# GpSimd makes one block's B product of a selective scan, and fillers stand around a gate's matmuls

## The chip, the cores and the metric

The kernel runs on the 8 cores of one Trainium2 chip. Every core runs the same program on its own data, without exchange between cores. Each core has five engines that work side by side, each through its own list in order: TensorE (PE, matmuls; its weight loads are shown as PEld), VectorE (DVE), ScalarE (ACT), GpSimd (POOL) and SyncE (SP, which issues transfers). They wait for each other by counting semaphores. The metric is device time in microseconds (us) of the slowest core, as a median over runs.

## The reference, cut to what matters

```python
x = x + gnn(layernorm(x), adj)            # relu(D^-1/2 (adj+I) D^-1/2 x W^T + b), 2048 x 256
x = x + ffn(layernorm(x))

def ffn(inputs):                          # L = 2048 rows, 256 wide, D_IN = 512, N = 16, 8 experts
    x1 = mamba_block(rmsnorm(inputs)) + inputs
    return moe(rmsnorm(x1)) + x1

def selective_scan(u, delta, A, Bm, Cm, Dp):
    dA  = delta * A                       # A = -exp(A_log), 16 states per channel
    dBu = delta * u * Bm                  # the B product
    dA_cs = exp(reverse_cumsum(shift(dA)))
    x = cumsum(dBu * dA_cs) / (dA_cs + 1e-12)
    return (x * Cm).sum(states) + u * Dp

def moe(x):                               # every row goes through all 8 experts
    g = softmax(x @ W_gate)               # the gate: 8 logits a row
    h = silu(x @ W1[e] + b1[e]);  o = h @ W2[e] + b2[e]
    return sum_e g[e] * o[e]
```

## The kernel before

Rows are cut into 8 blocks of 256. A core computes all blocks of the graph layer and of the scan, since the scan's state runs through all of them, but only its own block, the last one in its order (`OWN` = 7), goes through the gate and the experts. The "last block but one" is block `OWN - 1` = 6. Channels lie on partitions, 4 groups (`CI`) of 128, with the 256 rows of a block along the free side, so a whole block is a 128x1024 operand.

The order on each engine is written out by hand, as one list for each engine, and nothing is scheduled later. For each block b: ScalarE makes softplus in three passes (`abs_dt`, `exp_dt`, `log_dt`), VectorE makes `delta(b)` from it (`make_delta`), GpSimd makes `du(b)` = delta * u (L596 for blocks 0 to 5, L642 for block 6, L652 for block 7), TensorE spreads row 0 of B over the partitions into PSUM (`first_b`, L887), and `bu0` = du * B feeds VectorE's scan of the first state (`first_state`, L1454). The B product itself is made in two ways. For blocks 0 to 5, ScalarE copies the B row to SBUF (`keep_b0`, L1153, into `b0_rows`) and GpSimd multiplies (`make_input`, L601). For blocks 6 and 7, VectorE multiplies straight out of PSUM (`make_bu0`, L1445).

The other 15 states decay so fast that only the last 32 or 8 rows of the own block count for them, if a test says so: VectorE makes `rsum`, a reversed running sum of delta (L1534), GpSimd multiplies a few of its columns by A (`decays`, L656 and L658), VectorE takes their maximum (`worst`, L1542), TensorE turns it (L958), ScalarE writes it as `flag` (L1241), and VectorE and ScalarE branch on it. In VectorE's list the maximum stands ahead of the scan of block 6, then come the B product of block 7 and the scan of block 7.

GpSimd's list around this is: `du(6)` (L642), the products of gate and C for the late rows (L646 and L647, which wait for ScalarE's copy `late_kept`), one column (L651), `du(7)` (L652), al1 and al (L653, L654), `decays`, tl1 and tl (L662, L663), bul1 and bul (L666, L667), then the "end products" that this text speaks of: tl1 and tl times cg (L670, L671, after ScalarE's `tl_tanh`) and `th0` times `gc` (L674, after ScalarE's `th0_raised`).

TensorE's list around it is: the first half of the output projection (L947, part `gs`), the B row of block 7 (`first_b(OWN)`, L887), L958, 23 fillers (`keep_clock`, L882: matmuls of a unit matrix whose result nobody reads), the second half of the projection (L947, part `a_own`, which waits for VectorE's `yg_made`), 9 fillers, the transposes of the normed rows (L973), the gate's logits (L1015) and the experts' matmuls (L64), which from there to the end leave TensorE hardly any idle time.

Of the kernel before, what the change touches and what calls it, by code (L numbers as in the profile page):

```python
# [10 lines left out]
ALU = mybir.AluOpType  # L11
ACT = mybir.ActivationFunctionType
# [3 lines left out]
P = 128  # L16
# [3 lines left out]
BL = L // NCORES  # L20
NB = L // BL
TB = BL // P
OWN = NB - 1
CD = D // P
CI = DI // P
# [58 lines left out]
def build_program(force_general=False):  # L84
# [21 lines left out]
    with ctx:  # L106
# [5 lines left out]
        def sem(name):  # L112
            return ctx.enter_context(nc.semaphore(name))
# [9 lines left out]
        def delta(b):  # L123
            return arena[b][:, 0:CI, :]

        def du(b):
            return arena[b][:, CI:2 * CI, :]
# [26 lines left out]
        def view(at, *dims):  # L154
            v = shared[:, at:at + math.prod(dims)]
            if len(dims) == 2:
                v = v.rearrange("p (a b) -> p a b", a=dims[0])
            elif len(dims) == 3:
                v = v.rearrange("p (a b c) -> p a b c", a=dims[0], b=dims[1])
            return v  # L160
# [17 lines left out]
        b0_rows = (view(7696, BL), view(3600, BL))  # L178
# [22 lines left out]
        gc = zw_flat[:, 2 * LF + CI * BL:2 * LF + 2 * CI * BL].rearrange("p (m l) -> p m l", m=CI)  # L201
# [15 lines left out]
        def over_x(at, *dims):  # L217
            v = x_flat[:, at:at + math.prod(dims)]
            return v.rearrange("p (a b) -> p a b", a=dims[0])

        rsum = over_x(0, CI, BL)
        th0 = over_x(1024, CI, BL)
# [68 lines left out]
        def bank4(at):  # L291
            return ps[:, at:at + 2, :].rearrange("p a (b l) -> p (a b) l", b=2)
# [4 lines left out]
        def dt_bank(b):  # L297
            return I_ if b == OWN - 1 else DT_
# [6 lines left out]
        def soft_of(b):  # L305
            return over_x(0, CI, BL) if b == OWN else sp

        def input_of(b):
            return {OWN - 2: over_x(0, CI, BL), OWN: sp}.get(b, bu0)
# [66 lines left out]
        b0_kept = sem("b0_kept")  # L376
# [5 lines left out]
        du_made = sem("du_made")  # L382
        b0_done = sem("b0_done")
        bu0_made = sem("bu0_made")
        a0_made = sem("a0_made")
        scanned0 = sem("scanned0")
# [4 lines left out]
        th0_raised = sem("th0_raised")  # L391
        th0_gated = sem("th0_gated")
        decays_made = sem("decays_made")
        gs_made = sem("gs_made")
        gc_made = sem("gc_made")
# [7 lines left out]
        th0_made = sem("th0_made")  # L403
# [38 lines left out]
        def late1(v):  # L442
            return v[:, :, BL - LATE1:BL]

        def late(v):
            return v[:, :, BL - LATE:BL].unsqueeze(1).broadcast_to([P, NL, CI, LATE])
# [52 lines left out]
        def _(pool):  # L499
# [123 lines left out]
            def of_late1(i):  # L623
                return bc_late1[:, i:i + 1, :].broadcast_to([P, CI, LATE1])

            def of_late(i):
                return bc_late[:, i].unsqueeze(2).broadcast_to([P, NL, CI, LATE])
# [12 lines left out]
            pool.wait_ge(delta_made, CI * OWN)  # L640
            pool.wait_ge(late_spread, 3)
            pool.tensor_tensor(du(OWN - 1), delta(OWN - 1), u_buf[:, (OWN - 1) % 2], ALU.mult).then_inc(du_made, 1)  # L642

            pool.wait_ge(gate_made, CI)
            pool.wait_ge(late_kept, 1)
# [19 lines left out]
            pool.wait_ge(du_made, NB)  # L665
            pool.tensor_tensor(bul1, late1(du(OWN)), of_late1(0), ALU.mult).then_inc(bul_made, 1)  # L666
            pool.tensor_tensor(bul, late(du(OWN)), of_late(0), ALU.mult).then_inc(bul_made, 1)  # L667
            pool.wait_ge(tl_tanh, 1)
            pool.wait_ge(cg_made, 2)
            pool.tensor_tensor(tl1, tl1, cg1, ALU.mult).then_inc(tc_made, 1)  # L670
            pool.tensor_tensor(tl, tl, cg, ALU.mult).then_inc(tc_made, 1)  # L671
            pool.wait_ge(th0_raised, 1)
            pool.wait_ge(gc_made, 1)
            pool.tensor_tensor(th0, th0, gc, ALU.mult).then_inc(th0_gated, 1)  # L674

            def lower_w1(e):

# [20 lines left out]
        def _(pe):  # L698
# [186 lines left out]
            def row_of_xdbl(to, row):  # L885

                return pe.matmul(to, vec[DTR:XD, V_EYE + row:V_EYE + row + 1].broadcast_to([2 * NS, P]),  # L887
                                 xdbl[DTR:XD, :], start=True, stop=True, skip_group_check=True)

            def first_b(b):  # L890

                pe.wait_ge(xdbl_kept, b + 1)
                pe.wait_ge(preT_kept, CD * min(len(UNITS), b + 3))
                if b == OWN:
                    pe.wait_ge(bu0_made, OWN)
                elif b:
                    pe.wait_ge(b0_kept, b)
                row_of_xdbl(ps[:, T_, 0:BL], 0).then_inc(b0_done, 1)

# [70 lines left out]
            for t in range(TB):  # L970
                pe.wait_ge(xm_made, t + 1)
                for a in range(CD):
                    ins = pe.transpose(ps[:, 1 - a, t * P:(t + 1) * P],  # L973
                                       xm[:, t, a * P:(a + 1) * P], ident[:, :])
            ins.then_inc(xm_turned, 1)
            pe.wait_ge(xmT_kept, CD)
            def first_layer(e):
                at = 0 if e % 2 else I_
# [34 lines left out]
            for t in range(TB):  # L1013
                for a in range(CD):
                    ins = pe.matmul(ps[:, T_, t * NE:(t + 1) * NE], xmT[:, a, t * P:(t + 1) * P],  # L1015
                                    vcol(V_WG + a * NE, NE), start=(a == 0), stop=(a == CD - 1),
                                    skip_group_check=True)
            ins.then_inc(logits_done, 1)
            pe.wait_ge(x_high, 1)
            pe.wait_ge(x_low, 1)  # L1020
            first_layer(0)
# [17 lines left out]
        def _(act):  # L1039
# [87 lines left out]
            def abs_dt(b):  # L1127
                act.wait_ge(dt_done, CI * (b + 1))
                if b == OWN:
                    act.wait_ge(scanned0, OWN - 1)  # L1130
                elif b:
                    act.wait_ge(delta_made, CI * b)
                act.activation(soft_of(b), bank4(dt_bank(b)), ACT.Abs).then_inc(dt_kept, 1)

            def exp_dt(b):
                act.wait_ge(dt_kept, b + 1)
                me.did(act.activation(soft_of(b), soft_of(b), ACT.Exp, scale=-1.0))
# [40 lines left out]
            def silu_u(b):  # L1178
                if b >= 2:

                    act.wait_ge(du_made, b - 1)
                for m in range(CI):
                    act.wait_ge(conv_done, CI * b + m // 2 * 2 + 2)
                    act.activation(u_buf[:, b % 2, m, :], bank4(conv_bank(b))[:, m, :], ACT.Silu,  # L1184
                                   bias=vcol(V_CB + m)).then_inc(u_made, 1)
# [38 lines left out]
            keep_xdbl(OWN - 1)  # L1224
            silu_u(OWN)
            abs_dt(OWN - 1)
            exp_dt(OWN - 1)
            keep_xdbl(OWN)
            log_dt(OWN - 1)
# [7 lines left out]
            for m in range(CI):  # L1237
                act.activation(th0[:, m, :], rsum[:, m, :], ACT.Tanh, scale=ahalf_neg(ahalf, m, 0),
                               bias=tanh_bias[:, :]).then_inc(th0_made, 1)
            act.wait_ge(worst_turned, 1)  # L1240
            act.activation(flag[:, :], ps[0:1, 1, 0:1], ACT.Copy).then_inc(flag_made, 1)  # L1241
            act.wait_ge(al_made, 2)
# [2 lines left out]
            me.did(act.activation(tl_flat, tl_flat, ACT.Tanh, scale=0.5, bias=tanh_bias[:, :]))  # L1245
            me.wait()
            act.activation(tl_flat, tl_flat, ACT.Copy, bias=1.0).then_inc(tl_tanh, 1)
            act.wait_ge(th0_made, CI)
            act.activation(th0, th0, ACT.Copy, bias=1.0).then_inc(th0_raised, 1)

            def place_w1(e):

# [73 lines left out]
        def _(dve):  # L1326
# [114 lines left out]
            def make_bu0(b):  # L1441

                dve.wait_ge(b0_done, b + 1)
                dve.wait_ge(du_made, b + 1)
                dve.tensor_tensor(input_of(b), du(b), ps[:, T_, 0:BL].unsqueeze(1).broadcast_to([P, CI, BL]),  # L1445
                                  ALU.mult).then_inc(bu0_made, 1)
# [90 lines left out]
            me.wait(at)  # L1537
            dve.nop().then_inc(r_made, 1)

            make_bu0(OWN - 1)  # L1540
            dve.wait_ge(decays_made, 2)
            me.did(dve.tensor_reduce(worst[:, :], decays[:, :, :].rearrange("p m n -> p (m n)"),  # L1542
                                     AX, ALU.max))
# [250 lines left out]
```

## Time and profile before

| | us |
|---|---|
| median of 3 runs | 317.24 (315.68 to 317.45) |
| the profiled execution, its own time | 316.88 |
| its span on the slowest core (core 7), first to last instruction | 314.8 |
| around the span | 2.1 |
| spans of the eight cores | 311.2 to 314.8 |
| busy on core 7: TensorE, VectorE, ScalarE, GpSimd | 285.1, 212.9, 178.9, 122.7 |

Each core's span is its own, and the slowest one makes the time. TensorE's granted clock is shown as a share of full speed: 1.00 is 2.4 GHz and 0.50 is 1.2 GHz. The mean of it differs from core to core (0.952 to 0.973), because the eight cores lose it in different places. The busy shares are averages over stages with different limits, so the stage of the change, about 200 to 270 us, is read by itself.

### The profile page before, as it was taken

How to read it: one execution, taken by the hardware profiler on the slowest of the kernel's cores; microseconds unless marked ns; L12 is line 12 of the kernel's file. 1: busy time of each engine (PE TensorE's matmuls, PEld its weight loads, DVE VectorE, ACT ScalarE, POOL GpSimd, SP SyncE). 2: the span in 40 equal slices, each digit the busy share in tenths (PEclk: the TensorE clock that was granted, in tenths of full speed). 3: DMA queues.
4: the chain of work that ended last, by engine and by line, in shares of the span. 5: the costliest groups of instructions: out<-in, count | busy, mean ns of one | idle time of the engine just before them, and what ended most of it. 6: DMA issues, size and time to landing. Idle time of an engine off the chain costs nothing.

```text
span 314.8 us, 5361 instructions; the slowest of 8 cores (311.2 to 314.8 us)
## 1 busy us (share of the span) xinstructions
PE 285.1 (91%) x1484; PEld 248.1 (79%) x1484; DVE 212.9 (68%) x475; ACT 178.9 (57%) x334; POOL 122.7 (39%) x161
## 2 busy tenths in 40 slices
PE   1798999989999999999999999694779979999994
PEld 0587988778988888888888888482557769999994
DVE  1689889853429284694949678887678864576652
ACT  0454412111136285786959687899887836885450
POOL 1468688861100101522406061425198129733000
PEclk9997999999999999999999999979559996999999
DMA  7999999972100040304021030300300000000001
GB/s 171 292 351 333 344 349 336 308 252 86 50 2 1 6 132 3 137 1 140 0 70 71 4 133 1 140 0 15 130 1 2 0 0 3 1 2 0 2 0 39
DMA packets 6912, 30.75 MB, mean 98 GB/s; under 512 B 856, under 2 KB 1632, under 8 KB 4704
## 3 DMA queue, kind: packets, MB, share of 16 engines
q1 hardware_dynamic: 6736, 30.13, 28.9%
q10 hardware_dynamic: 144, 0.26, 0.3%
q8 instruction: 12, 0.20, 0.2%
q14 instruction: 20, 0.16, 0.2%
HBM read 29.86 MB, written 0.52 MB: 97 GB/s over the span
## 4 chain that ended last, share of the span: by engine, by line
PE 61%; DMA 11%; SPq 9%; issue 6%; DVE 6%; ACT 5%; POOL 1%; DVEq 0%; ACTq 0%; POOLq 0%
PE ps L738 27%; PE ps L64 16%; DMA arena<-adj_t 11%; PE ps L835 8%; SPq L472 5%; PE ps L855 5%; SPq L471 3%; PE ps L875 1%; PE ps L812 1%; PE ps L887 1%; DVE shared L1366 1%; POOL arena L652 1%; DVE win L1454 1%; DVE shared L1454 1%; SPq L468 1%
## 5 line engine op out<-in xcount | busy, mean ns | idle before, releaser
L738 PE MATMUL ps<-zw,arena 128*128 128x256 f32 x512 | 116.1, 381 | 0.0
L738 PEld LDWEIGHTS ps<-zw,arena 128*128 128x128 f32 x512 | 96.1, 190 | 14.1 <-issue 1.7
L1434 DVE SCALAR_TENSOR_TENSOR ps<-shared,vec,ps 128x256 f32<-128x256 f32 x96 | 38.4, 484 | 14.7 <-ACT ps L1175 14.7
L1366 DVE TENSOR_REDUCE shared<-arena 128x256 f32<-128x2048 f32 x8 | 29.6, 3703 | 3.9 <-DMA arena<-adj_t 3.8
L596 POOL TENSOR_TENSOR arena<-arena,shared 128x1024 f32<-128x1024 f32 x6 | 14.2, 2361 | 43.2 <-ACT ps L1175 41.6
L64 PE MATMUL ps<-shared_parts,arena_parts 128*128 128x256 f32 x192 | 27.3, 303 | 0.7 <-DVE shared_parts L1621 0.7
L64 PEld LDWEIGHTS ps<-shared_parts,arena_parts 128*128 128x128 f32 x192 | 26.3, 213 | 0.8 <-issue 0.8
L835 PE MATMUL ps<-shared,win 128*128 128x256 f32 x112 | 25.3, 379 | 0.0
L64 PE MATMUL ps<-arena_parts,shared_parts 128*128 128x256 f32 x192 | 24.6, 286 | 0.0
L64 PEld LDWEIGHTS ps<-arena_parts,shared_parts 128*128 128x128 f32 x192 | 23.9, 195 | 0.3 <-issue 0.3
L835 PEld LDWEIGHTS ps<-shared,win 128*128 128x128 f32 x112 | 21.3, 190 | 2.9
L586 POOL TENSOR_TENSOR qr<-q,mhalf 128x4 f32<-128x4 f32 (+1 forms) x9 | 8.7, 971 | 36.5 <-DVE q L1398 36.5
L1267 ACT ACTIVATE ps<-ps,vec 128x256 f32<-128x256 f32 x32 | 13.0, 446 | 11.5 <-PE ps L64 11.4
L855 PE MATMUL ps<-shared,wx 128*128 128x256 f32 x64 | 16.6, 405 | 2.6 <-ACT shared L1184 2.6
L718 PE MATMUL ps<-shared 128*128 128x256 f32 x64 | 16.6, 413 | 1.1 <-DVE shared L1352 1.1
L680 POOL TENSOR_TENSOR arena_parts<-arena,arena_parts 128x1024 fp32r<-128x1024 f32 x6 | 14.3, 2392 | 8.1 <-ACT arena_parts L1254 8.1
L1071 ACT ACTIVATE zw<-zw,deg 128x256 f32<-128x256 f32 x16 | 7.2, 501 | 17.1 <-POOL deg L521 17.1
L1648 DVE TENSOR_TENSOR shared_parts<-ps,shared_parts 128x512 fp32r<-128x512 f32 x16 | 11.0, 688 | 8.3 <-ACT shared_parts L1273 8.3
L855 PEld LDWEIGHTS ps<-shared,wx 128*128 128x128 f32 x64 | 12.1, 200 | 4.8 <-issue 3.3
L1361 DVE TENSOR_REDUCE shared<-arena 128x256 f32<-128x1024 f32 x8 | 15.6, 1948 | 0.4 <-issue 0.4
L718 PEld LDWEIGHTS ps<-shared 128*128 128x128 f32 x64 | 12.9, 208 | 3.5 <-issue 1.5
L1116 ACT ACTIVATE shared<-ps,vec 128x256 f32<-128x256 f32 x14 | 5.9, 471 | 16.5 <-PE ps L812 16.5
(194 smaller groups left out, 504.7 us busy)
## 6 DMA issues: line engine op xcount, KB each, us to landing
arena<-adj_t SPq DMA_DIRECT2D x16, 1024.0 KB, 31.1
arena<-w SPq DMA_DIRECT2D x16, 512.0 KB, 4.0
xrow<-x SPq DMA_DIRECT2D x4, 512.0 KB, 8.0
win<-w_in SPq DMA_DIRECT2D x1, 1024.0 KB, 28.0
wout<-w_out SPq DMA_DIRECT2D x1, 512.0 KB, 26.4
shared<-gnn_wt ACTq DMA_DIRECT2D x1, 256.0 KB, 6.0
wx<-w_x SPq DMA_DIRECT2D x1, 256.0 KB, 25.9
shared<-w_dt SPq DMA_DIRECT2D x1, 256.0 KB, 24.3
```

The lines of the kernel that those rows point to most:

```text
L64: ins = pe.matmul(to, lhs[a], rhs[b], start=start and i == 0, stop=stop and i == len(passes) - 1, skip_group_check=True)
L472: sync.dma_start(arena[b][:, HEAD:NT, :], adj_t[b, :, HEAD:NT]).then_inc(adj_tail[b], 16)
L596: pool.tensor_tensor(du(b), delta(b), u_buf[:, b % 2], ALU.mult).then_inc(du_made, 1)
L680: pool.tensor_tensor(weights_low(e)[:, 0:W1S], weights(e)[:, 0:W1S], weights_high(e)[:, 0:W1S], ALU.subtract).then_inc(w1_low, 1)
L718: ins = pe.matmul(ps[:, 4 + i % 2, t * D:(t + 1) * D], zT[:, c, at:at + P], w_gnn[:, c, :], start=(c == 0), stop=(c == CD - 1), skip_group ...
L738: ins = pe.matmul(ps[:, GNN_BANK[k], i * D:(i + 1) * D], arena[t // TB][:, j, (t % TB) * P:(t % TB + 1) * P], zw[:, j, :], start=start, st ...
L835: ins = pe.matmul(ps[:, conv_bank(b) + m // 2, (m % 2) * BL:(m % 2 + 1) * BL], win[:, c, m * P:(m + 1) * P], src[:, c, :], start=(c == 0), ...
L855: ins = pe.matmul(ps[:, xdbl_bank(b), 0:BL], wx[:, m, :], u_buf[:, b % 2, m, :], start=(m == 0), stop=(m == CI - 1), skip_group_check=True)
L1267: act.activation(hid[:, m, :], hid[:, m, :], ACT.Silu, bias=vcol(V_B1 + CI * e + m))\
L1361: dve.tensor_reduce(headsum[:, i % 2, :], arena[b][:, POOLED:HEAD, :].rearrange("p j l -> p l j"), AX, ALU.add).then_inc(heads_summed, 1)
L1366: dve.tensor_reduce(colsum[:, i % 2, 0, :], arena[b][:, HEAD:NT, :].rearrange("p j l -> p l j"), AX, ALU.add).then_inc(cols_summed, 1)
L1434: ins = dve.scalar_tensor_tensor(u, stage[:, i, j:j + BL], vcol(V_CW + TAPS * i + j), u, ALU.mult, ALU.add)
```

## The change

It does four things. GpSimd makes the B product of block 6 from `b0_rows` right behind `du(6)`, and VectorE's `make_bu0(OWN - 1)` is gone; for that ScalarE copies that B row too (`keep_b0(OWN - 1)`, between `abs_dt` and `exp_dt`), and TensorE's `first_b(OWN)` waits for this copy instead of for the product. GpSimd's end products come in another order: `th0` times `gc` stands ahead of the two products with cg. ScalarE's raising of `th0` by one stands ahead of the flag. Two fillers stand ahead of the gate's logits and two behind.

```diff
@@ GpSimd
             pool.tensor_tensor(du(OWN - 1), delta(OWN - 1), u_buf[:, (OWN - 1) % 2], ALU.mult).then_inc(du_made, 1)
+            pool.wait_ge(b0_kept, OWN)
+            pool.wait_ge(du_made, OWN)
+            pool.wait_ge(scanned0, OWN - 2)
+            pool.tensor_tensor(input_of(OWN - 1), du(OWN - 1),
+                               b0_rows[(OWN - 1) % 2].unsqueeze(1).broadcast_to([P, CI, BL]),
+                               ALU.mult).then_inc(bu0_made, 1)
...
+            pool.wait_ge(th0_raised, 1)
+            pool.wait_ge(gc_made, 1)
+            pool.tensor_tensor(th0, th0, gc, ALU.mult).then_inc(th0_gated, 1)
             pool.wait_ge(tl_tanh, 1)
             pool.wait_ge(cg_made, 2)
             pool.tensor_tensor(tl1, tl1, cg1, ALU.mult).then_inc(tc_made, 1)
             pool.tensor_tensor(tl, tl, cg, ALU.mult).then_inc(tc_made, 1)
-            pool.wait_ge(th0_raised, 1)
-            pool.wait_ge(gc_made, 1)
-            pool.tensor_tensor(th0, th0, gc, ALU.mult).then_inc(th0_gated, 1)
@@ TensorE
                 pe.wait_ge(preT_kept, CD * min(len(UNITS), b + 3))
-                if b == OWN:
-                    pe.wait_ge(bu0_made, OWN)
-                elif b:
+                if b:
                     pe.wait_ge(b0_kept, b)
                 row_of_xdbl(ps[:, T_, 0:BL], 0).then_inc(b0_done, 1)
...
             ins.then_inc(xm_turned, 1)
+            keep_clock(2)
             pe.wait_ge(xmT_kept, CD)
...
             ins.then_inc(logits_done, 1)
+            keep_clock(2)
             pe.wait_ge(x_high, 1)
@@ ScalarE
             abs_dt(OWN - 1)
+            keep_b0(OWN - 1)
             exp_dt(OWN - 1)
...
+            act.wait_ge(th0_made, CI)
+            act.activation(th0, th0, ACT.Copy, bias=1.0).then_inc(th0_raised, 1)
             act.wait_ge(worst_turned, 1)
...
             act.activation(tl_flat, tl_flat, ACT.Copy, bias=1.0).then_inc(tl_tanh, 1)
-            act.wait_ge(th0_made, CI)
-            act.activation(th0, th0, ACT.Copy, bias=1.0).then_inc(th0_raised, 1)
@@ VectorE
-            make_bu0(OWN - 1)
             dve.wait_ge(decays_made, 2)
```

On GpSimd, between `du` of block 6 and the maximum's input, the list before reads as follows; `arena` holds delta and du, `xrow` the gate and `rsum`, `amat` the matrix A.

```order
127 L642 TENSOR_TENSOR arena<-arena,shared 128x1024
128 L646 TENSOR_TENSOR zw<-xrow 128x128
129 L647 TENSOR_TENSOR zw<-xrow 128x448
130 L651 COPY xrow<-after 128x4
131 L652 TENSOR_TENSOR arena<-arena,shared 128x1024
132 L653 TENSOR_TENSOR zw<-amat,arena 128x128
133 L654 TENSOR_TENSOR zw<-amat,arena 128x448
134 L656 TENSOR_TENSOR shared<-amat,xrow 128x4
135 L658 TENSOR_TENSOR shared<-amat,xrow 128x4x14
```

In the changed list the same stretch has one row more; its line numbers are 6 higher behind the insertion.

```order
127 L642 TENSOR_TENSOR arena<-arena,shared 128x1024
128 L646 TENSOR_TENSOR shared<-arena,shared 128x1024
129 L652 TENSOR_TENSOR zw<-xrow 128x128
130 L653 TENSOR_TENSOR zw<-xrow 128x448
131 L657 COPY xrow<-after 128x4
132 L658 TENSOR_TENSOR arena<-arena,shared 128x1024
133 L659 TENSOR_TENSOR zw<-amat,arena 128x128
134 L660 TENSOR_TENSOR zw<-amat,arena 128x448
135 L662 TENSOR_TENSOR shared<-amat,xrow 128x4
136 L664 TENSOR_TENSOR shared<-amat,xrow 128x4x14
```

The whole-block product (128x1024) of block 6 now stands ahead of `du(7)` and of the two `decays` products, which keep their places in the row.

On TensorE, around the gate, the list before has the transposes, the logits and the first expert layers next to each other.

```order
97 L882 MATMUL ps<-ones,ident 128x256 x9
98 L973 MATMUL ps<-ident,xrow 128x128 x4
99 L1015 MATMUL ps<-vec,zw 128x8 x4
100 L64 MATMUL ps<-shared_parts,arena_parts 128x256 x24
101 L1024 MATMUL ps<-ident,gw 8x128 x2
```

In the changed list fillers (L888 now) stand between them.

```order
97 L888 MATMUL ps<-ones,ident 128x256 x9
98 L977 MATMUL ps<-ident,xrow 128x128 x4
99 L888 MATMUL ps<-ones,ident 128x256 x2
100 L1020 MATMUL ps<-vec,zw 128x8 x4
101 L888 MATMUL ps<-ones,ident 128x256 x2
102 L64 MATMUL ps<-shared_parts,arena_parts 128x256 x24
103 L1030 MATMUL ps<-ident,gw 8x128 x2
```

Two pairs of 128x256 fillers have come in, ahead of the logits and ahead of the first expert layer.

## Rows read from the trace of the kernel before

**Rows 1.** Spans and mean granted clock of the cores.

```profile
core 0: 314.5 us, clock 0.964
...
core 7: 314.8 us, clock 0.952
```

**Rows 2.** Chain that ended last, core 7: start, us, what.

```profile
232.77 2.31 POOL arena L652
...
236.60 0.24 POOL shared L658
236.94 0.23 DVE worst L1542
```

**Rows 3.** Timeline of VectorE, core 7: start, us, line, operation [idle before <- releaser].

```profile
235.46 1.22 DVE L1445 TENSOR_TENSOR shared<-arena,ps 128x1024 f32<-128x1024 f32 x1 [0.34 <-DVE xrow L1534]
236.94 0.21 DVE L1542 TENSOR_REDUCE worst<-shared 128x1 f32<-128x60 f32 x1 [0.26 <-POOL shared L658]
...
237.43 2.67 DVE L1454 TENSOR_TENSOR_SCAN shared<-ps,carry,shared 128x256 f32<-128x256 f32 x4
```

**Rows 4.** Timeline of GpSimd, core 7.

```profile
204.25 2.36 POOL L601 TENSOR_TENSOR shared<-arena,shared 128x1024 f32<-128x1024 f32 x1 [0.20 <-POOL arena L596]
...
228.31 2.36 POOL L642 TENSOR_TENSOR arena<-arena,shared 128x1024 f32<-128x1024 f32 x1 [1.85 <-DVE arena L1420]
231.09 0.46 POOL L646 TENSOR_TENSOR zw<-xrow 128x128 f32<-128x128 f32 x1 [0.42 <-ACT xrow L1232]
...
242.51 2.35 POOL L674 TENSOR_TENSOR xrow<-xrow,zw 128x1024 f32<-128x1024 f32 x1
```

**Rows 5.** Timeline of GpSimd, core 0.

```profile
233.91 0.45 POOL L646 TENSOR_TENSOR zw<-xrow 128x128 f32<-128x128 f32 x1
```

**Rows 6.** Timeline of ScalarE, core 7.

```profile
202.25 0.40 ACT L1153 ACTIVATE shared<-ps 128x256 f32<-128x256 f32 x1
...
224.31 0.37 ACT L1196 ACTIVATE dt_parts<-ps 32x256 fp32r<-32x256 f32 x1 [0.41 <-PE ps L855]
```

**Rows 7.** Timeline of TensorE, core 0 (an f32 matmul counts twice).

```profile
216.68 3.65 PE L855 MATMUL ps<-shared,wx 128*128 128x256 f32 x8 [3.39 <-ACT shared L1184]
...
233.90 5.33 PE L947 MATMUL ps<-wout,zw 128*128 128x256 f32 x16 [2.25 <-ACT xrow L1232]
239.64 0.67 PE L887 MATMUL ps<-shared,vec 32*128 32x256 f32 x2 [0.40 <-DVE shared L1445]
240.49 0.19 PE L958 MATMUL ps<-ones,worst 128*1 128x2 f32 x2 [0.19 <-DVE worst L1546]
...
251.49 3.70 PE L947 MATMUL ps<-wout,win 128*128 128x256 f32 x16 [0.45 <-DVEq L1581]
...
260.81 1.03 PE L1015 MATMUL ps<-vec,zw 128*128 128x8 f32 x8 [0.74 <-DVE zw L1617]
262.54 3.10 PE L64 MATMUL ps<-shared_parts,arena_parts 128*128 128x256 f32 x24 [0.70 <-DVE shared_parts L1621]
```

**Rows 8.** Timeline of TensorE, core 7.

```profile
215.55 1.96 PE L855 MATMUL ps<-shared,wx 128*128 128x256 f32 x8 [2.55 <-ACT shared L1184]
...
237.67 0.19 PE L958 MATMUL ps<-ones,worst 128*1 128x2 f32 x2 [0.17 <-issue]
...
252.22 4.05 PE L882 MATMUL ps<-ones,ident 128*128 128x256 f32 x18
...
259.73 5.46 PE L64 MATMUL ps<-shared_parts,arena_parts 128*128 128x256 f32 x24 [0.70 <-DVE shared_parts L1621]
...
265.27 3.36 PE L64 MATMUL ps<-shared_parts,arena_parts 128*128 128x256 f32 x24
```

**Rows 9.** TensorE by stretches, core 0: stretch: us, busy (count), granted clock, DMA, GB/s.

```profile
213.40:216.60 3.20, 0.00 (x0) 1.00 0.01 3
216.80:220.10 3.30, 3.30 (x8) 0.50 0.00 0
```

**Rows 10.** The same for core 7.

```profile
259.10:265.70 6.60, 5.97 (x28) 0.50 0.01 4
```

## The prediction

> **What bounds the kernel now.** I read the spans of the cores first, since the slowest one makes the time: core 7 with 314.8 us, core 0 close behind with 314.5 [rows 1]. So a term counts only as far as it holds on the core that is slowest afterwards, and I carry core 0 and core 7 side by side. Second, the chain that ended last, at 232 to 238 us, the stage of the change: it runs through GpSimd's `du(7)` (L652) and `decays` (L658) into VectorE's maximum (L1542), and on into the scans [rows 2]. Third, VectorE's timeline there: behind the reversed sum it makes the B product of block 6 (L1445, from 235.46, 1.22 us), and then still waits 0.26 us for GpSimd's L658 before the maximum and the scan of block 6 can go [rows 3]. So in this stage VectorE is not the limit; GpSimd's list is, by a hair. Fourth, TensorE's timeline and its granted clock on both cores. After the gate's logits core 7 runs at 0.50 from 259.1 to 265.7 us [rows 10], and the first expert layer takes 5.46 us there and the second 3.36 [rows 8]; on core 0 the first takes 3.10 [rows 7].
>
> **GpSimd's new product.** It is the same 128x1024 operation as L601, 2.36 us, and it waits for its own forerunner, which costs L601 0.20 us of idle time [rows 4]. On core 7, L642 ends at 228.31 + 2.36 = 230.67; the product runs from 230.87 to 233.23; L646, which had waited 0.42 us for ScalarE and started at 231.09 [rows 4], starts at about 233.2, so 2.1 later. On core 0 L646 follows L642 without any idle time [rows 5], so there nothing is absorbed: 0.20 + 2.36 = 2.56. Everything behind it in GpSimd's list moves by this: `du(7)`, `al`, and `decays`, whose L658 releases VectorE. VectorE saves the product of 1.22 us and the 0.34 of idle ahead of it [rows 3], but the maximum stands ahead of the scan in its list, so the saving only lengthens its wait from 0.26 to some 3.9 us (0.26 + 1.22 + 0.34 + 2.1). The scan of block 6, which began at 237.43 [rows 3], begins at 239.5. **Plus 2.1 us on core 7, plus 2.56 on core 0.** A bound from below is nothing at all, if the product fitted into GpSimd's idle time; the only idle time ahead of L658 is the 0.42, so I take the full shift.
>
> **ScalarE's copy of the B row** is an L1153, 0.40 us [rows 6], ahead of `exp_dt(6)`. The next L1196 waits 0.41 us for TensorE's L855 [rows 6], so the copy fits into that wait: nothing. On a core without the wait it would add up to 0.40, so the bounds are 0 and 0.4; I take 0.
>
> **The other order at the end.** `th0` times `gc` (L674) ended at 242.51 + 2.35 = 244.86 [rows 4]. With two small products behind it instead of ahead, and GpSimd 2.1 later, it ends no later than some 247. VectorE wants it behind both scans: 239.5 + 2.67 + 0.34 + 1.22 + 2.67 = 246.4, and then it has its late-row scan to do first. The two products that are now last are wanted after that again. The raising of `th0` delays the flag, but the flag is wanted only behind scan and product, at 239.5 + 2.67 + 0.34 + 1.22 = 243.7. These moves I cost at nothing, covered by the scans; if the cover were gone the price would be at most the 2.35 of L674.
>
> **TensorE's new gap.** `first_b(7)` (L887) had waited 0.40 us for VectorE's product on core 0 [rows 7]; now it follows the projection at once, which gains nothing, since the B product of block 7 stands behind the scan. But the turned maximum (L958) comes later with GpSimd. On core 0 the projection ends at 233.90 + 5.33 = 239.23, L887 at 239.90, and L958 comes at 240.49 + 2.56 = 243.05, the fillers 0.4 later [rows 7]: a gap of 3.5 us with only 0.19 of work in it. On core 7 L958 came 0.17 after L887 [rows 8]; now 0.17 + 2.1 = 2.3, with the fillers 2.7 us after L887's end. What such gaps do is to be seen earlier in the same trace. Core 0 was idle for 3.39 us ahead of an L855, at 1.00, and fell to 0.50 for 216.8 to 220.1 [rows 7, 9]; those 8 matmuls took 3.65 us. Core 7 was idle for 2.55 ahead of the same line and took 1.96 [rows 8]. So I expect core 0's fillers to start slow and core 7's not. The price is what L855 lost, 3.65 - 1.96 = 1.7 us, less the 0.45 us by which the fillers ended ahead of the projection's second half [rows 7]: **plus 1.2 on core 0, nothing on core 7.** The bounds are 0, and 2.6 if it stays slow as long as at core 7's gate (5.46 + 3.36 - 2 x 3.10). The Trainium skill ("TensorE: Matmul & The Clock Gate", section on HAM oscillation) states that a wait between two bursts of matmuls can throttle the clock again, so that the next burst starts cold. Taken for every such wait, it would add 1.2 to core 7 as well; core 7's L855, which came out of its wait at full speed, does not bear that out, core 0's does.
>
> **The gate's fillers.** Nine fillers take 4.05 us [rows 8], so two take 0.90. The first pair lies in an idle 0.74 ahead of the logits and makes them 0.16 later; the second lies in 0.70 ahead of the first expert layer [rows 7], of which 0.54 are left: **plus 0.36 on every core**, since TensorE has no idle time to speak of from there on. In return, TensorE works nearly without a break from the 9 fillers on, and the clock should stay up: on core 7 the first two layers then take about 3.10 each, **minus 2.6 there and nothing on core 0**, which kept its clock anyway.
>
> **The sum.** Core 7: 314.8 + 2.1 + 0.36 - 2.6 = 314.7. Core 0: 314.5 + 2.56 + 1.2 + 0.36 = 318.6. The fillers help a core that will not be the slowest any more. The slowest span goes from 314.8 to 318.6, plus 3.8; on the profiled execution's 316.88 that is **320.7 us**. That execution lies 0.36 below the median of the three, so 320.7 is, if anything, low. About 0.5% (1.6 us) is what a measurement of this kernel can tell from no change, so this is slower, by 1.1%.
>
> **The rivals.**
> - *GpSimd's shift alone* (0.26). The gap does not pull the clock down on the slowest core: 314.5 + 2.56 + 0.36 = 317.4, a time of 319.5. For it: the gap holds a small matmul, and core 0's clock rose only shortly before. Against it: the 3.39 us of idle time that did it earlier.
> - *The two changes cancel* (0.13). In executions other than the profiled one, the slowest core may be one that loses its clock at the gate, as core 7 did. Then it is 2.1 + 0.36 - 2.6, nearly 0: about 317. For it: core 7 was the slowest. Against it: core 0, which lost nothing there, is only 0.3 behind [rows 1].
> - *Faster* (0.04). GpSimd's product is absorbed: were there a hole of 2.56 us in its list ahead of `decays`, L658 would end where it ended, VectorE's stage would stay as it was (its saving cannot pass L658), and a slowest core that lost its clock at the gate would have 0.36 - 2.6: a time of 314.6. It decides from the point where L658 ends no later than 236.84; the only hole seen is 0.42 us [rows 4], so this is unlikely.
> - *Two falls* (0.07). The gate's fillers do not hold the clock. Core 7 then has 2.1 + 0.36 and, if it falls in the gap too, 1.2, without the gain: a time of 320.5. A core like core 0 that falls in the gap and now also at the gate has 318.6 + 2.6 in its span: 323.3.
>
> **How the numbers follow.** The likeliest case, 0.50, is 320.7, by itself 319.4 to 322 (a fall that costs nothing, or 2.6). The range for 8 in 10 takes in the shift alone and a part of the cancelling, and on top the longer fall: 317.9 to 322.0. Slower by over 0.5% (above 318.8): the likeliest, most of the shift alone and the two falls, 0.81; within 0.5%: the cancelling and what is left of the shift alone, 0.15; faster: 0.04.
>
> **What would show it.** In the changed profile VectorE's maximum should wait 3 to 4 us for GpSimd's `decays` (the line that was L658), on every core, and the new product should take 2.36 us directly behind `du(6)`. The fillers behind the turned maximum should show 0.50 on some cores, those with the longer gap, and their projection's second half should wait for TensorE itself. At the gate the first expert layer should take about 3.1 us on all cores. Wrong I would be if the maximum's wait stays under 1 us (then GpSimd's list is not what it waits for), if no core falls in the gap (then 319.5), or if the slowest core is one that gained at the gate.

## The result, and the profile after

The changed kernel takes 319.03 us (median of 10 runs, 318.49 to 319.49), the kernel before 317.38 us in the same comparison. The ratio is 1.007, 95% interval 1.0049 to 1.009: slower by 0.7%, some 2.2 us. The forecast was 320.7, with a range of 317.9 to 322.0: slower as forecast, and 1.7 us too high. Ratios in this document leave out executions in which one die ran disturbed: none of the ten of the changed kernel, but 9 of 14 of e7, 4 of 10 of e8 and 4 of 8 of e9, against 3 of 31 of the kernel before in the same comparisons.

The profiled execution of the changed kernel took 318.78 us, 1.7 more than its longest span. Its cores (us, mean granted clock):

```profile
core 2: 317.1 us, clock 0.959
...
core 4: 312.7 us, clock 0.973
...
core 7: 314.6 us, clock 0.967
```

Core 2 is now the slowest, where core 7 was [rows 1]. In the ten executions the slowest core was 2, 4, 2, 2, 4, 0, 7, 5, 0 and 1: no core is the slow one by its nature.

The chain that ended last, core 2 (start, us, what), runs through the same two engines as before [rows 2]:

```profile
235.77 0.46 POOL zw L652
...
240.07 1.03 POOL zw L660
...
241.27 0.24 POOL shared L664
...
241.60 0.23 DVE worst L1548
...
242.57 11.85 PE ps L888 x46
254.42 3.47 PE ps L951 x16
```

New in it is the end. Behind the maximum the chain before left TensorE out and followed VectorE's scans; now the 23 fillers and the projection's second half are links, so TensorE itself is what ends that stretch on core 2. GpSimd's timeline on core 2, to be held against [rows 4]:

```profile
230.89 2.36 POOL L642 TENSOR_TENSOR arena<-arena,shared 128x1024 f32<-128x1024 f32 x1 [1.84 <-DVE arena L1427]
233.46 2.36 POOL L646 TENSOR_TENSOR shared<-arena,shared 128x1024 f32<-128x1024 f32 x1 [0.20 <-POOL arena L642]
235.77 0.46 POOL L652 TENSOR_TENSOR zw<-xrow 128x128 f32<-128x128 f32 x1
...
244.32 2.35 POOL L676 TENSOR_TENSOR xrow<-xrow,zw 128x1024 f32<-128x1024 f32 x1
246.62 0.46 POOL L679 TENSOR_TENSOR zw<-zw 128x128 f32<-128x128 f32 x1
247.04 1.13 POOL L680 TENSOR_TENSOR zw<-zw 128x448 f32<-128x448 f32 x1
```

The product is there at 2.36 us with 0.20 of idle time ahead of it. VectorE on core 2, against [rows 3]:

```profile
241.60 0.22 DVE L1548 TENSOR_REDUCE worst<-shared 128x1 f32<-128x60 f32 x1 [4.36 <-POOL shared L664]
...
242.10 2.67 DVE L1461 TENSOR_TENSOR_SCAN shared<-ps,carry,shared 128x256 f32<-128x256 f32 x4
...
249.94 1.36 DVE L1579 TENSOR_TENSOR_SCAN zw<-zw,win 128x576 f32<-128x576 f32 x1
```

The maximum's wait has grown from 0.26 to 4.36 us. ScalarE's copy (L1159) took 0.40 us, and the pass behind it still waits, as in [rows 6]:

```profile
223.44 0.40 ACT L1159 ACTIVATE shared<-ps 128x256 f32<-128x256 f32 x1
...
226.90 0.37 ACT L1202 ACTIVATE dt_parts<-ps 32x256 fp32r<-32x256 f32 x1 [0.69 <-PE ps L861]
```

TensorE on core 2, against [rows 7, 8]:

```profile
233.22 5.26 PE L951 MATMUL ps<-wout,zw 128*128 128x256 f32 x16 [2.10 <-ACT xrow L1239]
238.40 0.69 PE L893 MATMUL ps<-shared,vec 32*128 32x256 f32 x2
242.34 0.19 PE L962 MATMUL ps<-ones,worst 128*1 128x2 f32 x2 [3.24 <-DVE worst L1552]
242.57 11.85 PE L888 MATMUL ps<-ones,ident 128*128 128x256 f32 x46
254.26 3.62 PE L951 MATMUL ps<-wout,win 128*128 128x256 f32 x16
...
262.08 0.67 PE L977 MATMUL ps<-ident,xrow 128*128 128x128 f32 x4 [0.32 <-DVE xrow L1620]
262.59 1.03 PE L888 MATMUL ps<-ones,ident 128*128 128x256 f32 x4
263.49 1.03 PE L1020 MATMUL ps<-vec,zw 128*128 128x8 f32 x8
264.38 1.11 PE L888 MATMUL ps<-ones,ident 128*128 128x256 f32 x4
265.22 3.13 PE L64 MATMUL ps<-shared_parts,arena_parts 128*128 128x256 f32 x24
```

And its stretches on core 2 (us, busy with count for PE, PEld, DVE, ACT, POOL, then the granted clock), to be held against [rows 9, 10]:

```profile
243.30:246.60 3.30, 3.30 (x9) 2.58 (x8) 2.79 (x5) 1.44 (x3) 3.30 (x2) 0.50 0.00 0
262.00:268.00 6.00, 5.92 (x43) 5.43 (x44) 2.93 (x8) 2.32 (x4) 4.20 (x3) 1.00 0.02 4
```

Seven of the eight cores fall to 0.50 in the fillers behind the new gap, each for about 3.4 us; they had been idle for 2.79 to 3.32 us ahead of the turned maximum (L962). Core 4 alone, idle for 2.13 us, stays at 1.00, and shows what the fillers take then, 10.17 instead of 11.85:

```profile
239.04 0.19 PE L962 MATMUL ps<-ones,worst 128*1 128x2 f32 x2 [2.13 <-DVE worst L1552]
239.43 10.17 PE L888 MATMUL ps<-ones,ident 128*128 128x256 f32 x46 [0.20 <-issue]
250.03 3.70 PE L951 MATMUL ps<-wout,win 128*128 128x256 f32 x16 [0.44 <-DVEq L1587]
```

At the gate every core is at 1.00.

**The end, cut at four starts.** The start of the projection's first half, of the maximum, of the projection's second half and of the first expert layer cut the end of the kernel into pieces that, where the clock stays up, repeat from core to core within a few hundredths (the last row within some tenths), so each change of the order can be read as one difference (us; the first line is when the stage begins, the last row is the sum, the span). Core 7's 55.07 holds, beside its fall at the gate, a stretch at 0.81 from 280 to 285 us.

| | before, core 0 | before, core 7 | after, core 2 | after, core 4 |
|---|---|---|---|---|
| first half starts | 233.90 | 231.09 | 233.22 | 230.37 |
| to the maximum | 5.86 | 5.85 | 8.38 | 7.94 |
| to the second half | 11.73 | 11.73 | 12.66 | 11.72 |
| to the first expert layer | 11.05 | 11.06 | 10.96 | 11.04 |
| to the end | 51.96 | 55.07 | 51.88 | 51.63 |
| span | 314.5 | 314.8 | 317.1 | 312.7 |

### The profile page after: what moved, and what is told of

The parts are those of the page before. It is cut to its first block, busy times and chain, and to the rows that moved or that the text cites. A ratio compares the mean times of both kernels' runs of the same rounds, so it can differ in the third digit from the quotient of the medians.

```text
span 317.1 us, 5381 instructions; the slowest of 8 cores (312.7 to 317.1 us)
## 1 busy us (share of the span) xinstructions
PE 285.4 (90%) x1492; PEld 248.3 (78%) x1492; DVE 212.4 (67%) x474; ACT 178.9 (56%) x335; POOL 125.0 (39%) x162
## 4 chain that ended last, share of the span: by engine, by line
PE 80%; ACT 5%; issue 5%; DVE 4%; DMA 2%; POOL 1%; ACTq 0%; DVEq 0%; POOLq 0%
PE ps L744 35%; PE ps L64 15%; PE ps L841 8%; PE ps L861 6%; PE ps L888 4%; PE ps L724 3%; DMA xrow<-x 2%; PE ps L737 2%; PE ps L893 1%; PE ps L818 1%; PE ps L881 1%; DVE shared L1373 1%; PE ps L951 1%; PE ps L713 1%; DVE stats L1350 1%
## 5 line engine op out<-in xcount | busy, mean ns | idle before, releaser
L64 PE MATMUL ps<-shared_parts,arena_parts 128*128 128x256 f32 x192 | 24.5, 284 | 0.0
L64 PEld LDWEIGHTS ps<-shared_parts,arena_parts 128*128 128x128 f32 x192 | 23.6, 192 | 0.1
L861 PE MATMUL ps<-shared,wx 128*128 128x256 f32 x64 | 18.5, 441 | 2.5 <-ACT shared L1190 2.5
L888 PE MATMUL ps<-ones,ident 128*128 128x256 f32 x72 | 18.0, 409 | 0.0
L861 PEld LDWEIGHTS ps<-shared,wx 128*128 128x128 f32 x64 | 13.7, 225 | 5.4 <-issue 3.4
L888 PEld LDWEIGHTS ps<-ones,ident 128*128 128x128 f32 x72 | 14.6, 206 | 2.4
```

Source lines behind the costliest of these rows:

```text
L64: ins = pe.matmul(to, lhs[a], rhs[b], start=start and i == 0, stop=stop and i == len(passes) - 1, skip_group_check=True)
L861: ins = pe.matmul(ps[:, xdbl_bank(b), 0:BL], wx[:, m, :], u_buf[:, b % 2, m, :], start=(m == 0), stop=(m == CI - 1), skip_group_check=True)
L888: pe.matmul(ps[:, bank, 0:BL], ident[:, :], ones[:, :], start=True, stop=True, skip_group_check=True)
```

## The experiments

All ratios are to the kernel before, with the 95% interval.

| kernel | ratio | interval |
|---|---|---|
| changed kernel | 1.007 | 1.0049 to 1.009 |
| e1: before, with the gate's fillers alone | 0.9962 | 0.9939 to 0.9986 |
| e2: changed, without the gate's fillers | 1.0108 | 1.0049 to 1.0167 |
| e3: changed, six fillers in the new gap | 1.0047 | 1.0019 to 1.0075 |
| e4: changed, `decays` ahead of `du(7)` | 0.9969 | 0.994 to 0.9999 |
| e5: changed, old order of the end products | 1.0067 | 1.0031 to 1.0103 |
| e6: changed, scan ahead of the maximum | 1.0005 | 0.9973 to 1.0037 |
| e7: e1 with 13 fillers in earlier waits | 0.9933 | 0.9899 to 0.9967 |
| e8: e7 with 4 more | 0.993 | 0.9903 to 0.9957 |
| e9: e8 with 4 behind the first half | 0.9899 | 0.9853 to 0.9945 |

**The two parts of the change, each by itself: e1 and e2.** The first is the kernel before with

```diff
+            keep_clock(2)
             pe.wait_ge(xmT_kept, CD)
...
+            keep_clock(2)
             pe.wait_ge(x_high, 1)
```

and the second is the changed kernel without these two lines.

> The kernel before with the four fillers around the gate's logits and nothing else of the change. Theory A (the whole change is the sum of GpSimd's shift of 2.1 to 2.6 us, a clock fall in the new gap of about 1.2, and a gain at the gate that counts on the slowest core): the measured +1.65 us less these two leaves about -1.9 for the fillers, so about 315.5 against 317.4, with the first expert layer at about 3.1 us on all cores. Theory B (as predicted: the fillers help only cores that do not make the time): +0.36 or nothing, 317.4 to 317.8.

> The changed kernel without the four fillers at the gate. Theory A: the gain at the gate is lost, about 319.0 + 1.9 = 320.9, and some cores show 0.50 behind the logits again. Theory B: 318.7, as the fillers only cost 0.36.

The fillers alone make the kernel before faster by 0.4% (1.2 us). Every core of e1 is at 1.00 from 257 to 266 us, and its first expert layer takes 3.12 to 3.14 us on all eight. The rest of the change alone, e2, is slower by 1.1% (3.4 us; 1.6 to 5.3 by its interval), and the changed kernel stands 1.1% above e1 as well (1.007 / 0.9962 = 1.0108). So the change is a loss of some 3.4 us and a gain of 1.2. What e2 loses again at the gate is to be seen on its slowest core, core 0, TensorE:

```profile
262.66 1.03 PE L1019 MATMUL ps<-vec,zw 128*128 128x8 f32 x8 [0.74 <-DVE zw L1621]
264.39 4.59 PE L64 MATMUL ps<-shared_parts,arena_parts 128*128 128x256 f32 x24 [0.70 <-DVE shared_parts L1625]
```

The first expert layer takes 4.59 instead of 3.13 us, the price of one fall; cores 0, 3, 6 and 7 have it. The two falls are not independent in this trace: the three cores that stayed at 1.00 behind the gap (0, 6 and 7) all fall at the gate, and of the five that fell behind the gap only core 3 does.

**The fall behind the new gap: e3.** Six fillers, into a bank of PSUM that is free there, stand between `first_b(OWN)` and the wait for the maximum.

```diff
-            pe.wait_ge(worst_made, 1)
             pe.wait_ge(u_made, CI * NB)
+            keep_clock(6, 1)
+            pe.wait_ge(worst_made, 1)
```

> The changed kernel with 6 more fillers (2.7 us) in TensorE's new gap, between the B row of block 7 and the turned maximum; GpSimd's and VectorE's lists stay as they are. Theory A: the clock holds at 1.00, the 23 fillers behind take 10.2 us instead of 11.85, and the time falls by about 1.2, to 317.8. Theory B (the fall is hidden behind VectorE, and the whole loss is GpSimd's shift): no change, 319.0.

No core falls there any more. TensorE of its slowest core, core 1:

```profile
242.50 0.19 PE L962 MATMUL ps<-ones,worst 128*1 128x2 f32 x2 [0.15 <-DVE worst L1552]
242.73 10.17 PE L888 MATMUL ps<-ones,ident 128*128 128x256 f32 x46
253.61 3.69 PE L951 MATMUL ps<-wout,win 128*128 128x256 f32 x16 [0.71 <-DVEq L1587]
```

From the maximum to the second half it is 11.73 us on every core, as before the change, where the seven fallen cores of the changed kernel have 12.64 to 12.81. So the fall is worth 0.9 to 1.1 us on a core that has it. The time moves by 0.23% (0.7 us), in that direction, but the intervals overlap. The maximum still waits 4.36 us, so the larger part of the loss lies elsewhere.

**The order on GpSimd: e4.** `du(7)` and the two products behind it go behind `decays`.

```diff
-            pool.tensor_tensor(du(OWN), delta(OWN), u_buf[:, OWN % 2], ALU.mult).then_inc(du_made, 1)
-            pool.tensor_tensor(al1, a_late1, late1(delta(OWN)), ALU.mult).then_inc(al_made, 1)
-            pool.tensor_tensor(al, a_late, late(delta(OWN)), ALU.mult).then_inc(al_made, 1)
...
+            pool.tensor_tensor(du(OWN), delta(OWN), u_buf[:, OWN % 2], ALU.mult).then_inc(du_made, 1)
+            pool.tensor_tensor(al1, a_late1, late1(delta(OWN)), ALU.mult).then_inc(al_made, 1)
+            pool.tensor_tensor(al, a_late, late(delta(OWN)), ALU.mult).then_inc(al_made, 1)
```

> The changed kernel with three products on GpSimd (du of block 7, al1 and al, 3.8 us together) moved from ahead of decays to right behind it; GpSimd still makes the B product of block 6. Theory A (it is the order in GpSimd's list that holds VectorE's maximum): the maximum's wait falls from 4.4 us to under 1, TensorE's gap closes to under 1 us and no core falls in it, and the time is about 315 to 316. Theory B (GpSimd as a whole is the limit, whatever its order): the late-row products come later instead and the time stays at 318.5 to 319.

The shift of `decays` is gone, and with it nearly the whole loss: the ratio is that of e1 within its interval. From the projection's first half to its second it is 18.2 to 18.3 us on every core, where the kernel before has 17.6 and the changed kernel 19.7 to 21.2. VectorE of its slowest core, core 3:

```profile
238.93 0.22 DVE L1548 TENSOR_REDUCE worst<-shared 128x1 f32<-128x60 f32 x1 [0.80 <-POOL shared L661]
...
247.27 1.62 DVE L1579 TENSOR_TENSOR_SCAN zw<-zw,win 128x576 f32<-128x576 f32 x1
...
251.31 0.76 DVE L1585 TENSOR_TENSOR zw<-zw 128x576 f32<-128x576 f32 x1 [1.09 <-POOL zw L680]
```

and GpSimd, core 3:

```profile
247.63 1.51 POOL L679 TENSOR_TENSOR zw<-zw 128x128 f32<-128x128 f32 x1
249.10 2.11 POOL L680 TENSOR_TENSOR zw<-zw 128x448 f32<-128x448 f32 x1
```

The wait has moved: GpSimd has the same work to do, and VectorE now meets it 12 us later, at the last end product. It waits 1.09 us there because GpSimd's last two products, beside VectorE's scan and product, took 1.51 and 2.11 us instead of the 0.46 and 1.13 of the changed kernel; at those times they would have ended at about 249.2 (an estimate), ahead of VectorE's 250.2. So `decays`, behind `du(7)` in a list lengthened by 2.56 us, was the place where the loss was paid; elsewhere the longer list costs some 0.7 us here, and that only by this overlap.

**The order of the end products: e5.** `th0` times `gc` and ScalarE's raising of `th0` go back to their old places. On GpSimd:

```diff
-            pool.wait_ge(th0_raised, 1)
-            pool.wait_ge(gc_made, 1)
-            pool.tensor_tensor(th0, th0, gc, ALU.mult).then_inc(th0_gated, 1)
...
+            pool.wait_ge(th0_raised, 1)
+            pool.wait_ge(gc_made, 1)
+            pool.tensor_tensor(th0, th0, gc, ALU.mult).then_inc(th0_gated, 1)
```

> The changed kernel with one part undone: GpSimd's end products and ScalarE's raising of th0 stand in the order of before (the products with cg first, then th0 times gc). Theory A (these moves are covered by VectorE's two scans): no change against the changed kernel, about 319.0, and th0 times gc still ends before VectorE wants it. Rival: the new order pays for part of GpSimd's shift; then up to 2.35 us more, 321.

1.0067 against 1.007: no difference. On core 7 GpSimd's product then starts at

```profile
247.02 2.35 POOL L680 TENSOR_TENSOR xrow<-xrow,zw 128x1024 f32<-128x1024 f32 x1
```

and ends at 249.37; VectorE wants it at 251.68. The cover had 2.3 us left.

**The saved product put to use: e6.** VectorE scans block 6 and makes the B product of block 7 ahead of the maximum, and scans block 7 ahead of reading the flag, so that the 1.22 us it saves don't end as a wait. Six of TensorE's fillers stand ahead of the turned maximum and 14 instead of 23 behind it.

```diff
+            first_state(OWN - 1)
+            make_bu0(OWN)
...
-            first_state(OWN - 1)
-            make_bu0(OWN)
```

> The changed kernel with VectorE's list turned round: the scan of block 6 and the B product of block 7 stand ahead of the maximum, the scan of block 7 ahead of reading the flag, so that the wait for decays holds nothing up; TensorE has 6 fillers ahead of the turned maximum and 14 instead of 23 behind it. Theory A (the loss is only that the maximum, which waits for GpSimd's longer list, stood ahead of the scans): the scan of block 6 starts right behind the reversed sum, VectorE's stage ends about 1.6 us earlier than in the kernel before, less what late products on GpSimd then cost, and with the gate's gain the time is 314 to 315.5, below both kernels. Rival (moving the product to GpSimd cannot pay, because GpSimd's list ends the stage whatever VectorE does): VectorE waits for the end products instead, and the time stays at 316 to 317.

The rival had the time: nothing is gained over the kernel before, and e1, with the same gate fillers, lies 0.4% lower, though the ends of the two intervals overlap. The trace agrees: from the projection's first half to its second it is 17.8 to 18.3 us here and 17.6 in e1. But the rival's reason, a wait for the end products, is not there. VectorE, core 7:

```profile
236.63 2.68 DVE L1461 TENSOR_TENSOR_SCAN shared<-ps,carry,shared 128x256 f32<-128x256 f32 x4 [0.34 <-DVE xrow L1541]
...
241.26 2.68 DVE L1461 TENSOR_TENSOR_SCAN win<-ps,shared 128x256 f32<-128x256 f32 x4
...
244.70 3.77 DVE L1579 TENSOR_TENSOR_SCAN zw<-zw,win 128x576 f32<-128x576 f32 x1
```

and GpSimd, core 7:

```profile
243.38 2.34 POOL L676 TENSOR_TENSOR xrow<-xrow,zw 128x1024 f32<-128x1024 f32 x1
245.69 0.45 POOL L679 TENSOR_TENSOR zw<-zw 128x128 f32<-128x128 f32 x1
246.11 1.14 POOL L680 TENSOR_TENSOR zw<-zw 128x448 f32<-128x448 f32 x1
```

The scan of block 6 starts at once and the maximum does not wait. But the late-row scan now falls into GpSimd's end products and takes 3.77 us instead of 1.36: 2.41 us are lost again. The second half of the projection waits 2.60 us for VectorE there.

**Fillers in other waits: e7, e8, e9.** These keep the product on VectorE and ask how far fillers alone go. In e7 they stand, beside the gate's four, ahead of the projections to delta and B of blocks 6 and 7 and ahead of the first half of the output projection.

```diff
+            keep_clock(4, T_)
...
+            keep_clock(3, T_)
...
+            pe.wait_ge(gate_made, CI)
+            keep_clock(3, DT_)
...
+            pe.wait_ge(u_made, CI * NB)
+            keep_clock(3, 1)
```

e8 has two more ahead of the turning of block 7's rows and two behind it, and e9 has besides

```diff
+            keep_clock(4, 1)
...
-            keep_clock(23)
+            keep_clock(21)
```

between the first half and `first_b(OWN)`.

> The kernel before with the four fillers at the gate, and 13 more in four earlier waits of TensorE in the same stage: 4 ahead of the x projection of block 6, 3 ahead of its dt projection, 3 ahead of the dt projection of block 7, 3 ahead of the first half of the output projection. The product stays on VectorE. Theory A (of the change only the clock's part pays, and more of it is to be had): the clock holds at 1.00 from about 210 us on, where all cores of the kernel before show 0.50 for some 7 to 17 us between 216 and 238; the slowest core's stage comes up to 2 us earlier, and the time is about 314 to 315. Theory B (TensorE is not waited for in this stage, so its clock there is worth nothing, and fillers only get in the way): 316 to 317.

> The same with 4 more fillers, 2 on either side of the transposes of the last graph unit (about 201 to 204 us), where half the cores fall to 0.50 ahead of the in projection of block 7. Theory A: up to 1 us less than with the 13 alone on cores that fell there; 313.5 to 315. Theory B: no change or a little more, since these waits are short and two fillers do not fit into each of them.

> The kernel before with the gate fillers, the 17 fillers in earlier waits of TensorE, and now four more between the first half of the projection and the following block's cumulative sum, in the 2 us in which the run with 17 still lost its clock; the run of fillers ahead of the second half is two shorter. Theory A (the lost clock of that stretch was on the path of the slowest core): every core holds 1.00 from there to the end, the 21 fillers take about 9.3 us where 23 took 10.2 to 13, and the time is 0.5 to 1.5 us below the run without these four, 313.5 to 314.5 us. Rival (the chain of VectorE ends that stretch whatever TensorE's clock): the clock holds too, but the second half of the projection only waits longer, and the time stays within 0.5 us of that run, 314.6 to 315.6.

All three are faster than the kernel before, by 0.7%, 0.7% and 1.0%. Against e1 (0.9962) all three intervals overlap, and between e7 and e8 the times show no difference. The clock did not hold everywhere as e7's first theory had it: cores 1, 4, 5 and 7 of e7 and cores 0, 2, 3 and 7 of e8 fall behind the first half. Core 3, the slowest of e8, does so in its 2 us of idle time there:

```profile
236.69 1.17 PE L887 MATMUL ps<-shared,vec 32*128 32x256 f32 x2 [2.04 <-DVE shared L1456]
...
237.91 12.96 PE L882 MATMUL ps<-ones,ident 128*128 128x256 f32 x46
250.71 3.62 PE L956 MATMUL ps<-wout,win 128*128 128x256 f32 x16
```

In e9 the same core is at 1.00 there:

```profile
235.59 0.66 PE L887 MATMUL ps<-shared,vec 32*128 32x256 f32 x2 [0.32 <-DVE shared L1457]
...
236.67 9.30 PE L882 MATMUL ps<-ones,ident 128*128 128x256 f32 x42
247.44 3.71 PE L956 MATMUL ps<-wout,win 128*128 128x256 f32 x16 [1.47 <-DVEq L1593]
```

From the maximum to the second half core 3 has 13.91 us in e8 and 11.73 in e9, and on every core of e9 the clock is at 1.00 from 237 us to the last matmul. So the trace has it as the first theory said. The time is 0.3% lower, about 1 us as expected, but the intervals overlap, so that four more fillers help is not shown by the times alone. e9's slowest core, core 2, fell earlier, at 230 to 237 us. e9 is the fastest version of the study by these ratios.

## Why the prediction was right in its direction and 1.7 us too high

- **GpSimd's new product shifts `decays`, and the maximum waits**: right, in kind and size. From the projection's first half to the maximum it is 2.52 us more on core 2 than on core 0 before (8.38 against 5.86), where I had 2.1 to 2.56, and e4 shows that the shift is the cause. On most cores it is the upper end, on core 7 too (8.36); core 4 has 2.09, with 0.4 absorbed, which is what I had expected of core 7. The maximum's wait is 4.36 us, over the 3 to 4 that I named for every core: that came from core 7's 2.1, and the same sum with 2.56 gives 4.38. On core 4 it is 3.92, as summed.
- **ScalarE's copy, the order of the end products**: nothing, as predicted. The wait behind the copy is still there on seven cores (0.39 to 0.69 us); core 4 has none left, and no run takes the copy out by itself. e5 shows the order alone.
- **TensorE's new gap**: the fall is there, on the cores with the longer gap, and the second half then waits for nothing but TensorE. The price was 0.93 on core 2 where I had 1.2: the 23 fillers lose 1.68, as I had from L855, but of that 0.75 was slack and not 0.45. Wrong was which core the shorter gap would spare. I had given core 7 the 0.42 us that GpSimd waits for ScalarE; in this execution core 4 has that wait and was spared, and core 7, idle for 3.26 us, fell. In e2 and e5 it is much the same: seven cores idle for 3.16 to 3.27 us ahead of the turned maximum fell, eight idle for 2.04 to 2.72 did not, and core 3 of e2 fell after 1.74. I had set a rule of the Trainium skill ("TensorE: Matmul & The Clock Gate", section on HAM oscillation), that a wait between two bursts can throttle the clock again, below one row of core 7. The trace agrees with the rule on seven of eight cores.
- **The gate's fillers**: here the step failed, the one that I put as "The fillers help a core that will not be the slowest any more". I took plus 0.36 for the slowest core. Measured is minus 1.2 for the time (e1; e2 against the changed kernel gives the same, in overlapping intervals). Two things were wrong. The cost is nothing: from the logits to the first expert layer it is 1.73 us before (260.81 to 262.54 [rows 7]) and after (263.49 to 265.22). I had taken the idle times of 0.74 and 0.70 as the room for two fillers of 0.90, but the row of the transposes gives 0.67 as their time, and the fillers behind them start 0.51 after them. Start against start there was room for 0.91. And the gain is not lost on the slowest core. I had read which core it is from one execution; it changes from execution to execution, and a core that falls at the gate is 1.5 (4.59 against 3.13 in e2) to 2.6 us late (core 7 before), so such a core can be the slowest: core 7 before and core 0 in e2 are.

The sum with the measured terms: 2.5 for the shift and 0.9 to 1.1 for the fall are 3.4 to 3.6, and e2 shows 3.4, in a wide interval. Less 1.2 it is 2.2 to 2.4 us; measured are 2.2. The same by the profiled executions: core 0 of before, which I had carried, against core 2 of after is +2.52 to the maximum, +0.93 to the second half, -0.09 and -0.08 behind it, and -0.68 because core 2's stage began at 233.22 and not at 233.90: 314.5 + 2.6 = 317.1, the measured span. Of the 1.5 us by which my 318.6 was over it, 0.7 is when the stage began, which is chance between two executions, 0.3 the fall, 0.36 the fillers' cost, and 0.2 lies in the small differences. The other 0.4 between 320.7 and the profiled 318.78 is the time around the span, 1.7 us instead of 2.1.

The measured 319.03 lies below the 319.4 to 322 that I gave the likeliest case by itself, and close to the 319.5 of the shift alone. That rival's condition, no fall on the slowest core, is not what the trace shows: the fall is there, and the gate's fillers, which I had put at a cost, gained about as much. That the number comes so close to that rival's is chance.

The rival of the two changes cancelling had the right mechanism, a slowest core that loses its clock at the gate, but took all of the 2.6 as the gain and left out the fall behind the gap. *Two falls* took it that the gate's fillers would not hold the clock; they do, on every core. Without them both falls do occur on one core: in e2 core 3 falls behind the gap and again at the gate (12.79 us from the maximum to the second half, 53.44 from the first expert layer to the end).

What stays open is why the one core falls in a wait and another does not. In the new gap its length sorts all cores but one, but elsewhere length alone does not settle it: in e6 core 1 fell in the wait of 2.14 us ahead of the second half, and core 7 did not in its 2.60; in e8 core 3 fell behind the first half in 2.04 us, and cores 4 and 6 did not in the same 2.04.

## What to carry to other kernels

Work that is moved to another engine is paid where that engine's list is next waited for, and what the first engine saves is only a longer wait if that wait stands ahead of its next work in its list. Where the time is that of the slowest of eight cores and each core loses its clock at another place, take a gain on any core that falls as a gain on the slowest one with some chance, and don't fix the slowest core from one execution. Read the room for an inserted instruction from start to start, not from the idle time in a row whose ends are modelled.

## What the runs showed of the hardware

VectorE and GpSimd held each other up where VectorE's instruction had two operands in SBUF, the on-chip memory of most operands here. In e6 VectorE's scan with two inputs in SBUF (L1579) started at 244.70 on core 7, within GpSimd's product, and took 3.77 us there and 3.31 on core 1 instead of 1.36: on core 7 it ended 1.2 us after the last of three GpSimd instructions in a row, which all kept their usual times (2.34, 0.45, 1.14). On cores 3 and 4 of the same run both paid: the scan took 2.23, and GpSimd's last two 1.51 to 1.52 and 2.10 to 2.11. In e4 both paid on every core: on core 3 GpSimd's last two took 1.51 and 2.11 instead of 0.46 and 1.13, and VectorE's scan and product 1.62 and 1.41 instead of 1.36 and 1.20. VectorE's scans of the first state, which take one of their inputs from PSUM (`ps` in the rows), where TensorE's results lie, ran beside GpSimd's list in 2.67 to 2.68 throughout. Which pairs hold each other up fits the Trainium skill ("SBUF — State Buffer", section "Who interferes with whom"): a VectorE instruction with two SBUF inputs contends with a GpSimd instruction that reads SBUF, and one with at most one, outside VectorE's two-port modes, does not. The same section of the Trainium skill has the order of issue decide which of the two is blocked; in e6 the scan started within GpSimd's product on core 7 and on core 3 alike, and only on core 7 did GpSimd go on unhindered, so why one core differs from another stays open.
